# A graph network's mean layer on one core: float32r feature parts, edge features split in place, degrees summed earlier

**Trace summary.** One profiled execution on the slowest core, in us unless ns is written; L12 is line 12 of the kernel. 1 busy time (PEld: TensorE's weight loads), 2 busy tenths in 40 slices (PEclk: granted clock), 3 DMA queues, 4 the chain that ended last, 5 costly groups with the idle time before them and its releaser, 6 DMA issues. The chain is left out here.

```text
span 2000.6 us, 56404 instructions
## 1 busy us (share of the span) xinstructions
PE 1641.9 (82%) x23017; PEld 1481.7 (74%) x23017; DVE 1450.6 (73%) x2380; ACT 1239.6 (62%) x1982; POOL 881.2 (44%) x549
## 2 busy tenths in 40 slices
PE   4599999975588883388889888893799799999995
PEld 1599999974476662287778777783799698898895
DVE  6788899853587775489999999994788454444445
ACT  1365666631355552298889888993566476666665
POOL 0689999820445543098888887900000000000000
PEclk9799999996699997688999998997899899999998
DMA  1100000002211121411110111001100100000001
GB/s 59 40 15 14 13 15 12 16 8 79 61 36 47 46 56 29 116 41 43 44 18 33 44 43 44 6 4 44 42 18 9 32 26 1 4 1 4 17 1 53
DMA packets 74762, 61.56 MB, mean 31 GB/s; under 512 B 21582, under 2 KB 67425, under 8 KB 74417
## 3 DMA queue, kind: packets, MB, share of 16 engines
q1 hardware_dynamic: 71191, 55.50, 9.8%
q0 software_dynamic: 3328, 2.56, 0.6%
HBM read 43.94 MB, written 14.10 MB: 29 GB/s over the span
## 5 line engine op out<-in xcount | busy, mean ns | idle before, releaser
L2463 ACT ACTIVATE branch_mask<-branch_row,att_att 128x3126 bf16<-128x3126 f32 (+1 forms) x208 | 458.5, 2288 | 47.8 <-DMA att_sums<-branch_mask 36.6
L2735 PE MATMUL sage_acc<-sage_cr,sage_hl 128*128 128x448 f32 x1750 | 378.7, 371 | 11.0 <-DVE sage_hl L2851 11.0
L497 POOL DMA_INDIRECT swp_slab<-records,e_rows x100 | 311.4, 3114 | 92.7 <-POOLq L120 56.4
L2540 PE MATMUL branch_acc<-branch_v,branch_mask 128*128 128x102 bf16 (+1 forms) x5000 | 299.9, 214 | 62.6 <-DVE branch_mask L2490 38.9
L2735 PEld LDWEIGHTS sage_acc<-sage_cr,sage_hl 128*128 128x128 f32 x1750 | 323.7, 189 | 37.0 <-DVE sage_hl L2851 11.2
L2761 ACT ACTIVATE sage_cr<-k_C 128x896 fp32r<-128x896 bf16 x250 | 235.6, 946 | 148.0 <-PE sage_acc L2735 142.9
L2496 DVE TENSOR_TENSOR branch_mask<-branch_mask,k_C 128x3126 bf16<-128x3126 bf16 (+1 forms) x208 | 312.4, 1548 | 16.8 <-ACT branch_mask L2463 15.3
L2540 PEld LDWEIGHTS branch_acc<-branch_v,branch_mask 128*128 128x128 bf16 (+1 forms) x5000 | 256.4, 100 | 89.3 <-DVE branch_mask L2490 43.1
L2821 DVE CAST sage_cr<-k_C 128x896 fp32r<-128x896 bf16 x250 | 127.5, 510 | 207.7 <-PE sage_acc L2735 207.7
L2688 POOL TENSOR_TENSOR sage_xr<-sage_xr,sage_b 128x640 f32<-128x640 f32 x5 | 7.8, 1577 | 471.2 <-DMA sage_xr<-x 471.2
L419 PE MATMUL swp_pw<-swp_hot,swp_low_hot 128*128 128x100 bf16 x1568 | 198.8, 216 | 12.4 <-DVE swp_hot L413 9.4
(11 more groups left out here) (307 smaller groups left out, 2882.9 us busy)
## 6 DMA issues: line engine op xcount, KB each, us to landing
branch_row<-dst_row SPq DMA_DIRECT2D x24, 384.0 KB, 5.9
mean_feat<-in_edge_attr SPq DMA_DIRECT2D x50, 144.0 KB, 2.2
branch_row<-dst_row SPq DMA_DIRECT2D x8, 411.0 KB, 6.6
table<-lin_tab SPq DMA_DIRECT2D x5, 340.0 KB, 4.8
branch_tab<-table SPq DMA_DIRECT2D x8, 212.5 KB
att_sums<-branch_mask SPq DMA_DIRECT2D x8, 212.5 KB, 2.4
mid_sums<-att_sums SPq DMA_DIRECT2D x5, 340.0 KB, 6.2
swp_slab<-records,e_rows POOLq DMA_INDIRECT x100
```

The lines of the kernel that those rows point to most:

```text
L497: pool.indirect_dma_start(slab[:, t % 2, j * ROW:(j + 1) * ROW, :].rearrange("p e f -> p (e f)"), None, k.records, bass.IndirectOffsetOnAx ...
L2463: nc.scalar.activation(mask[:, slot(e, s), cols(lo, hi)], row[:, e, cols(lo, hi)], ACT.Relu, bias=g.att[:, 1, bass.ds(h + s * heads, 1)], ...
L2540: ins = pe.matmul(block_of(e, t)[0:wide.stop - wide.start], mask[:, slot(e, s), wide], v[:, s, 0:2, :, :].rearrange("p x r c -> p (x r c)" ...
L2735: ins = pe.matmul(acc[:, bank, 0:hi - lo], hl[:, part, g % RING, :], cr[:, n % CR_SLOTS, lo - first:hi - first], start=g == 0 and part == ...
```

**Old kernel.**

| what | measured |
|---|---|
| TensorE busy, whole span | 1641.9 us (82%) |
| VectorE busy | 1450.6 us (73%) |
| ScalarE busy | 1239.6 us (62%) |
| GpSimd busy | 881.2 us (44%) |
| first and last transposed copy of the mean layer (L1171) | 529.8 and 757.5 us, 125 of 704 ns each |
| one-hots of the mean layer (L1085), 1280 elements | 100, 133.8 us busy |
| products of features (L1212), 320 columns, bfloat16 | 750, 126.5 us busy |
| last layer's float32r products (L2735), 448 columns | 1750, 378.7 us busy |
| VectorE's closing of the last strip (`finish`) | 767.78 to 772.74 us |
| ScalarE masks (L2463), 3126 columns | 2886 ns each |

**Task.**

```python
def _L1_gnn_ref(x, edge_index, W1, b1, W2, b2):
    row, col = (edge_index[0], edge_index[1])
    summed = segment_sum(x[col], row, num_segments=n)
    deg = segment_sum(ones(row.shape[0]), row, num_segments=n)
    agg = summed / maximum(deg, 1.0)[:, None]
    h = relu(agg @ W1.T + b1)
    return h @ W2.T + b2

# fourth layer (_L3_gnn_ref), five times:
    edge_emb = edge_attr @ ew.T + eb
    agg = segment_sum(x[src] + edge_emb, dst) + x + eb
    mean = agg / (segment_sum(ones, dst) + 1.0)[:, None]
    return mean @ W + b

x = layernorm(x + L0(x, src, dst, edge_weight, ...))
x = layernorm(x + L1(x, stack([src, dst]), ...))
x = layernorm(x + L2(...))
x = layernorm(x + L3(x, edge_attr_16, src, dst, ...))
```

**Modification.** The features are kept in two float32r parts (value and rest) in place of three bfloat16 ones, and `cs` is float32r. The degrees are no longer multiplied out but summed: ScalarE copies ready stretches of C in place with a running sum during the sweep, and VectorE adds the rest at the start of `gin_nodes`. Edge features come in batches of 12 x 128 edges into four buffers; all three parts are read as the upper 16 bits of float32 values where they lie (the value, its rest, the rest of that), and VectorE makes the two rests; ScalarE and GpSimd no longer split. Batches stand in 15 of 25 steps, the closing of a strip comes at step 11, and the additions to C's diagonal are spread over the strips. In `gin_nodes` the second bias is a product on TensorE and the normalization is ScalarE's. In the last layer the second stack of edge weights is padded with zeros from 51 to 102 rows.

```diff
+GROUPS = 4
 CHUNKS = ((0, 6), (6, 12), (12, 18), (18, TILES))
+EQ = 12
+EP = (1 + 3) * FE
+DEGREES = ((0, 12, 2), (12, 18, 1), (18, 21, 1))
...
             return (pw[:, n % QUADS, 0:QW * 2 * KEYS].rearrange("p (w f j) -> p w f j", w=QW, f=2)[:, :, part]
                     .rearrange("p w (t a) -> p a w t", t=WD))
 
+        sums_at = {}
+        for r, (_, hi, every) in enumerate(DEGREES):
...
+                        act.wait_ge(evicted, first[hi] * QB)
+                        done = k.C[:, s, lo * P:hi * P]
+                        nc.scalar.activation(done, done, ACT.Copy, accum_out=k.degrees[:, r, s:s + 1])
 
             @block.tensor
...
+                    dve.tensor_reduce(more[:, :], part_of(0), mybir.AxisListType.XY, ALU.add).then_inc(more_ready, 1)
+                    dve.wait_ge(more_ready, n + 1)
+                    dve.wait_ge(more_added, n + 1)
+                    dve.tensor_tensor(k.degrees[:, 0, :], k.degrees[:, 0, :], more[:, :], ALU.add).then_inc(more_added, 1)
...
             def _(dve):
                 link = Chain(dve, chain)
 
+                def degrees():
+                    sums = len(DEGREES)
+                    done = DEGREES[-1][1] * P
+                    total, inverse = k.degrees[:, sums, :], k.degrees[:, sums + 1, :]
+                    count = Chain(dve, degree)
+                    count(dve.tensor_reduce(total, k.C[:, :, done:LIVE], AX_X, ALU.add))
+                    for r in range(sums):
+                        count(dve.tensor_tensor(total, total, k.degrees[:, r, :], ALU.add))
+                    count(dve.tensor_scalar(total, total, 1.0, None, ALU.max))
+                    dve.reciprocal(inverse, total)
+
                 def residual(i):
-                    y = nodes(i).rearrange("p (t f) -> p t f", f=D)
                     dve.wait_ge(o_ready, i + 1)
-                    dve.tensor_tensor(y, pO[:, i % 2, 0:SW].rearrange("p (t f) -> p t f", f=D),
-                                      mid(b2[:, :], STRIP), ALU.add).then_inc(taken, 1)
+                    dve.wait_ge(x_in[i], 16)
+                    dve.scalar_tensor_tensor(out=x[:, tiles(i), :],
+                                             in0=pO[:, i % 2, 0:SW].rearrange("p (t f) -> p t f", f=D), scalar=0.0,
+                                             in1=x[:, tiles(i), :], op0=ALU.max, op1=ALU.add).then_inc(taken, 1)
                     dve.wait_ge(taken, i + 1)
-                    dve.wait_ge(x_in[i], 16)
-                    link(dve.scalar_tensor_tensor(out=x[:, tiles(i), :], in0=y, scalar=0.0,
-                                                  in1=x[:, tiles(i), :], op0=ALU.max, op1=ALU.add))
                     for c in range(STRIP):
                         ins = dve.bn_stats(stats[:, c, :], x[:, i * STRIP + c, :])
                     ins.then_inc(counted, 1)
                     dve.wait_ge(counted, i + 1)
+                    if i > 1:
+                        dve.wait_ge(normed, i - 1)
                     for c in range(STRIP):
                         ins = dve.bn_aggr(mv[:, i % 2, c, :], stats[:, c, :])
                     link(ins)
                     dve.tensor_scalar(st[:, i % 2, 0, :], mv[:, i % 2, :, 1], LN_EPS, None, ALU.add).then_inc(var, 1)
 
-                def norm(i):
+                def shift(i):
...
                     dve.wait_ge(std, i + 1)
                     link(dve.reciprocal(st[:, i % 2, 1, :], st[:, i % 2, 1, :]))
-                    for c in range(STRIP):
-                        t = i * STRIP + c
-                        ins = dve.tensor_scalar(x[:, t, :], x[:, t, :], mv[:, i % 2, c, 0:1], st[:, i % 2, 1, c:c + 1],
-                                                ALU.subtract, ALU.mult)
-                    ins.then_inc(normed, 1)
-
-                dve.wait_ge(b2_in, 16)
+                    dve.scalar_tensor_tensor(out=st[:, i % 2, 0, :], in0=mv[:, i % 2, :, 0], scalar=-1.0,
+                                             in1=st[:, i % 2, 1, :], op0=ALU.mult, op1=ALU.mult).then_inc(shifted, 1)
+
+                def low_part(i):
+                    dve.wait_ge(high, i + 1)
+                    dve.tensor_tensor(parts[:, 1, tiles(i), :], x[:, tiles(i), :], parts[:, 0, tiles(i), :], ALU.subtract)
+
+                dve.tensor_copy(k.turner[:, :], k.ident[:, :])
+                degrees()
                 residual(0)
                 for i in range(STRIPS):
+                    shift(i)
                     if i + 1 < STRIPS:
                         residual(i + 1)
-                    norm(i)
-                    if i + 2 < STRIPS:
-                        dve.wait_ge(normed, i + 1)
+                    low_part(i)
...
+
+                def norm(i):
+                    act.wait_ge(shifted, i + 1)
+                    for c in range(STRIP):
+                        at = x[:, i * STRIP + c, :]
+                        ins = nc.scalar.activation(at, at, ACT.Identity, bias=st[:, i % 2, 0, c:c + 1],
+                                                   scale=st[:, i % 2, 1, c:c + 1])
+                    ins.then_inc(normed, 1)
+                    act.wait_ge(normed, i + 1)
+                    nc.scalar.activation(parts[:, 0, tiles(i), :], x[:, tiles(i), :], ACT.Copy).then_inc(high, 1)
...
                         pe.wait_ge(taken, i - 1)
                     for c in range(STRIP):
-                        ins = pe.matmul(pO[:, i % 2, c * P:(c + 1) * P], vT[:, i * SW + c * P:i * SW + (c + 1) * P],
-                                        w2[:, :], start=True, stop=True)
+                        at = pO[:, i % 2, c * P:(c + 1) * P]
+                        pe.matmul(at, vT[:, i * SW + c * P:i * SW + (c + 1) * P], w2[:, :], start=True, stop=False)
+                        ins = pe.matmul(at, k.ident[:, :], b2[:, :], start=False, stop=True)
                     ins.then_inc(o_ready, 1)
+
+                first(0)
+                for i in range(STRIPS):
+                    if i + 1 < STRIPS:
+                        first(i + 1)
+                    second(i)
...
-        cs = m.sb("cs", [P, CS, SW], BF16)
+        cs = m.sb("cs", [P, CS, SW], F32R)
...
-        deg = m.sb("deg", [P, 2, STRIP], F32)
+        deg, inverse = k.degrees[:, len(DEGREES), :], k.degrees[:, len(DEGREES) + 1, :]
...
-        feat = m.sb("feat", [P, GROUPS, EC // 2, FE], F32)
-        dst, key = m.sb("dst", [P, 2, EC], I32), m.sb("key", [P, 2, EC + 1], BF16)
-        eparts = m.sb("eparts", [P, GROUPS, EC // 2, ER], BF16)
-        hot = m.sb("hot", [P, 2, (EB + 1) // EG, P, EG], BF16)
+        feat = m.sb("feat", [P, GROUPS, 1 + 3, EQ, FE], F32)
+        upper = (feat.rearrange("p g j c f -> p (g j c f)").bitcast(BF16)
+                 .rearrange("p (g j c f h) -> p g j c f h", g=GROUPS, j=1 + 3, c=EQ, f=FE)[:, :, :, :, :, 1])
+        dst, key = m.sb("dst", [P, 2, EC], I32), m.sb("key", [P, 2, EC], BF16)
+        hot = m.sb("hot", [P, 2, EQ // EG, P, EG], BF16)
...
-        pE, pD = m.ps("pE", [P, ER]), m.ps("pD", [P, STRIP])
+        pE = m.ps("pE", [P, 2, BANK])
...
-        FIRST, HIDDEN, SECOND, ROOT = 2, 4, 6, 10
+        FIRST, HIDDEN, SECOND, ROOT = 2, 4, 6, 12
         FINISH, STORE, LOAD = 6, 16, 20
-        HB = EC // EB
-        with_batch = [(i, t) for i, t in steps if 1 <= t <= FINISH or FINISH + 5 <= t]
+        HB = EC // EQ
+        with_batch = [(i, t) for i, t in steps if t in (1, 3, 5) or (t >= FINISH + 5 and t not in (13, 19))]
+        NB = TILES * HB
+        assert len(with_batch) == NB
...
                     if g >= GROUPS:
-                        sp.wait_ge(low, g - GROUPS + 1)
-                    sp.dma_start(feat[:, g % GROUPS], a["edge_attr"][bass.ds(edges(t), EC * P), :]
-                                 .rearrange("(p c) f -> p c f", c=EC)[:, h * EC // 2:(h + 1) * EC // 2, :]
+                        sp.wait_ge(chunks, g - GROUPS + 1)
+                    sp.dma_start(feat[:, g % GROUPS, 1], a["edge_attr"][bass.ds(edges(t), EC * P), :]
+                                 .rearrange("(p c) f -> p c f", c=EC)[:, h * EQ:(h + 1) * EQ, :]
                                  ).then_inc(feat_in[g % GROUPS], 16)
...
+                def lower_part(g):
+                    dve.wait_ge(feat_in[g % GROUPS], 16 * (g // GROUPS + 1))
+                    dve.tensor_tensor(feat[:, g % GROUPS, 2], feat[:, g % GROUPS, 1], upper[:, g % GROUPS, 1],
+                                      ALU.subtract).then_inc(lower, 1)
+
+                def low_part(g):
+                    dve.wait_ge(lower, g + 1)
+                    dve.tensor_tensor(feat[:, g % GROUPS, 3], feat[:, g % GROUPS, 2], upper[:, g % GROUPS, 2],
+                                      ALU.subtract).then_inc(low, 1)
+
                 def match(n):
                     t, b = divmod(n, HB)
                     if b == 0:
                         dve.wait_ge(dst_in[t % 2], 16 * (t // 2 + 1))
-                        dve.tensor_scalar(key[:, t % 2, 0:EC], dst[:, t % 2, :], float(t * P), None,
```

(126 more changed lines are left out.)

77 lines of the change are left out of this document (26 added, 51 removed).

**Predicted.** The prediction took TensorE and VectorE to share the mean layer's limit before, and VectorE to bound it after. It summed 2006 - 47 (mean layer) + 7 (sweep and degrees) to about 1966 us, range 1938 to 1990 us.

**Effect.** Faster: a run takes 3.1% less time than it did.

The kernel after takes 1942.89 us, the median of four runs (1940.57 to 1944.83), against 2006.18 us before in the same session. The ratio is 0.9688, with a 95% interval of 0.9673 to 0.9704: 63 us, or 3.1%, faster. The profiled execution has a span of 1943.0 us, 57.6 us less than the 2000.6 us of the one profiled before. The execution profiled before was faster than its kernel's median, so the two profiles show 6 us less than the medians do.

A forecast was written before the change was run, and what follows sets the result against it.

The forecast's parts named there:

- forecast level: Feature layer before the mean layer: its time stays level, as its bias moves onto TensorE.
- 2 us charged for the degrees: Degree sums: their other work, besides the in-place copies in the sweep, costs 2 us.
- 5 us lost in the sweep: Sweep: 75 in-place copies add some 70 us on ScalarE that mostly hide; 5 us charged.
- The one-hots' time: Mean layer, VectorE: 75 one-hots of 1536 elements at 785 x 1.2 = 0.94 us each.
- 1446 ns at the median because GpSimd works on the same edge parts at the same time: Mean layer before: one-hot builds take 785 ns undisturbed, 1446 ns at the median, slowed by GpSimd's simultaneous work.
- VectorE as the bound: Mean layer after: VectorE's 15 batches of 2.0 us plus closing and small work make a strip 37 to 38 us.
- TensorE's strip as 27 us: Mean layer after: 15 steps of 1.17 us and 10 of 0.9 us, with four float32r products at 0.55 us.
- The layer's 47 us: Mean layer: a strip falls from 47 to 37.5 us, 9.5 us a strip, 47 us for the layer.
- The way to the other side: One-hots miss the fast rate (1.7 us each, 60 us more), sweep loses 10 us: 2028 us; slower 0.06.

**Why the prediction was right, and where it was not.**

The forecast was 1966 us with a range of 1938 to 1990; the measured 1942.89 us lies in it, near its fast end. The direction and the main stage were right. The kernel gained 63 us where 40 were forecast.

By stage, the two profiled executions differ by 57.6 us: 40.7 in the mean layer (forecast 47), 10.5 between the sweep and that layer (forecast level, with 2 us charged for the degrees), 7.6 in the last layer (no term), 0.2 and 1.0 us lost elsewhere (forecast 5 us lost in the sweep). That the sum lies in the range owes something to errors on both sides: the layer's gain was forecast too high, the rest of the kernel's too low.

**The main cause of the gain** lies in the mean layer, 40.7 of the 57.6 us. TensorE has less to do there, and its batches of edges are ready earlier. It is busy for 166.3 us in place of 198.6, and idle for 20.7 in place of 29.1. Both halves are needed. With the degree products alone left out, the old layer got 3.2 us shorter, since TensorE then waited for the batches. With the batches' supply alone mended (one-hots, the matrices that mark each edge's target, at their fast rate, and GpSimd's subtractions left out) it got 27.0 us shorter. In the new kernel, two more products a step made the layer 21.9 us longer, and slow one-hots made it 44.3 us longer. These do not add up to shares: what each half is worth depends on whether the other is there. Which steps hold a batch, the four buffers and the batches of twelve were not run by themselves.

**Why the one-hots became fast** is shown. In the kernel before, half the batches of nine keys started at an odd bfloat16 element; such a one-hot took 1445 to 1496 ns with GpSimd idle, one that started at an even element 785 to 827 ns, for the same 1280 elements. Batches of twelve start at even elements and take 950 ns at the median for 1536. With the keys of the new kernel moved by one element every one-hot took 1.74 us or more and the kernel 1992.6 us, 50 us more. In the old kernel even starts alone gained 14.8 us: there other waits took over. The Trainium skill, "VectorE: DVE Perf Modes", Mode 2×_1P, asks for 4-byte alignment for two results a cycle on 16-bit operands; the traces agree. Another page of the Trainium skill, "Vector Engine (DVE) Microarchitecture Reference", Performance modes, says that 4-byte alignment makes no difference with two sources; for the operands here (pairs of keys, each pair read 128 times in a row) it does, and the measurement decides.

**The one-hots' time: the size was right, the reason was wrong.** The forecast was 0.94 us each, from the shortest one seen, scaled by length; 0.95 us was measured. But the step "1446 ns at the median because GpSimd works on the same edge parts at the same time" failed. With GpSimd's subtractions left out of the kernel before, the median stayed at 1451 ns; with even starts alone it fell to 826 ns. The number came out by luck: the change happened to remove the odd starts too, which the forecast did not know of. GpSimd did cost something: without its subtractions the old kernel took 1983.3 us, with even starts 1992.6 us, with both 1979.8 us.

**VectorE as the bound: this step failed, though its sum came out.** The forecast took TensorE's strip as 27 us and VectorE's as 37 to 38; a strip takes 37.4 us. But when both subtractions of the new kernel moved to GpSimd, VectorE's busy time in 170 us of the layer fell from 139.7 to 112.5 us and the kernel stayed at 1946.4 us. TensorE's share had been undersized. A step in which nothing waits takes 0.94 us without and about 1.33 us with a batch, where the forecast had 0.9 and 1.17, so 25 steps are 10 x 0.94 + 15 x 1.33 = 29.4 us. Four float32r products take 0.70 us, not 0.55: they come every 0.147 us, but the first, behind the bfloat16 transposes, takes 0.23 us to the next. (The row that the forecast used, 216 ns for 448 columns, gives 0.154 us for 320 columns, not 0.14.) The forecast also left out the strip's float32 node products, 4.3 us by the two long steps that hold them (4.1 and 2.04 us in place of 0.94; some of that is waiting). That makes 33.7 us, and 33.6 us are busy in the profile. The rest is mostly waiting for one-hots, behind the closing of a strip above all. So TensorE bounds most steps and VectorE some: two more products a step, 36 us of work, made the kernel 25 us slower, and letting VectorE build a one-hot between the two halves of a strip's layer norm made the layer 3.5 us shorter.

**The fewer products, counted last,** are worth less than the supply: with one-hots and edge parts no longer late, the old products give a layer of 200.7 us and the new arrangement 187.0 us, 13.7 us less. That figure also holds the two subtractions now on VectorE and all else that the layer changed.

**The layer's 47 us** were measured as 40.7, from first to last copy. Five strips of 9.5 us were counted; they gained 5.3, 10.5, 11.4, 8.6 and 4.9 us. In the first, TensorE of the new kernel waits 4.87 us for the DMAs of weights and biases. The strip of the forecast was one from the middle, where the gain is largest.

**The sweep was charged too much.** 5 us stood for the in-place sums on ScalarE; without them the sweep's products lasted 360.3 us against 362.2, and the kernel was not faster.

**The way to the other side** priced one-hots at 1.7 us as 60 us more. They then took 1.75 us, and the kernel lost 50 us, since VectorE had idle time to give. The 2028 us given for it are also a us or more under the terms named (2006 - 47 + 60 + 10 = 2029).

**Two gains were missed altogether.** In the last layer the forecast saw the padding from 51 to 102 rows only as more zeros and gave it no term. It shortened that layer by 7.6 us: with the rows alternating between 102 and 51, the next weights were loaded 0.29 us after the product before had started, with equal rows together with its start. 14 edge products took 4.17 us before and 2.81 us after, 0.10 us less each. Undoing the padding alone made the new kernel 1955.3 us, and padding alone made the old one 1995.4 us. The second gain is the stretch between the sweep and the mean layer, 10.5 us shorter, where the forecast said level. The last node product of the first layer and the first copy of the mean layer were 21.9 us apart before and are 12.5 us apart after, and three things could make it so: no chain of ScalarE and GpSimd splits stands at the end of the first layer, TensorE waits for no table, and ScalarE for no edge features. How the 9.4 us divide among these was not settled. The last two alone brought the first copy 3.8 us nearer in the old kernel, which then lost 3.5 us in the layer and ran at 2006.9 us. TensorE stood 5.06 us there for the DMAs of weights and biases, as it stands 4.87 us in the new kernel: an earlier start can pay only when the loads that the first steps need come earlier too, which no run tried.

**What to carry to other kernels.**

When the times of one instruction fall into two tight groups, look at its operands' addresses before looking for a neighbour: an offset of one bfloat16 element made a two-source VectorE operation 1.8 times as long (785 to 827 ns against 1445 to 1496), and a batch or row length of odd size does that to every second batch. The shortest duration seen is a sound price for the form that meets the condition always, even where the reason is not yet known. Find the bound from the steps that run free and count all that the engine does in a period, also what comes once a strip. Where two engines both hold a loop up, expect little from relieving one of them, and judge the two together. When a stage starts earlier, look at what its first instructions wait for: here 5 us went to loads of weights and biases. And give products that follow each other the same number of rows, padding with zeros if need be.

**What the runs showed of the hardware.**

- With matmuls of 102 and 51 rows in turn, the weight load of each started 0.29 us after the matmul before it, and so did its product (448 columns, bfloat16); the load engine was idle for 13.3 to 13.5 us in front of 70 such loads. With 102 rows in all of them the load started with the matmul before, and products came every 0.19 us. Whether it is the change of rows or the 51 rows themselves was not separated.
- VectorE's `is_equal` on bfloat16 with both operands from SBUF, GpSimd idle: 776 to 827 ns for 1280 elements at an even start of the keys, 1445 to 1496 ns at an odd one; 941 to 960 ns and 1741 to 1762 ns for 1536.
- The same subtractions of 192 float32 elements took 351 and 358 ns at the median on VectorE and 507 and 508 ns on GpSimd. VectorE's small key operation (36 elements) took 705 ns at the median in the old kernel, 177 ns there with GpSimd's subtractions left out, and 175 ns in the new one.
- Products of 320 columns in a row came every 0.136 us in bfloat16 and every 0.147 us in float32r; the first float32r product behind bfloat16 transposes took 0.23 us to the next, in each of the 125 steps.
- The granted clock of TensorE in the layer was 1.00 of full speed from 531 us on in the new kernel, and 0.93 from 533 us on with the keys at odd starts, where it stood idle for one-hots 36 times, 42.6 us in all.
